# Constant products in TensorE's waits in a recurrent network of four blocks on eight cores

### Which function is being tuned?

```python
def _layernorm(x): return (x - mean(x)) / sqrt(var(x) + 1e-5)

def _time_mix(x, p):
    sx = _shift(x) - x
    mix = tanh((x + sx * p['x_maa']) @ p['tm_w1'])         # five groups of 32
    mw, mk, mv, mr, mg = einsum('nfe,fed->fnd', mix, p['tm_w2'])
    wx = x + sx * (p['w_maa'] + mw)                        # kx, vx, rx, gx alike
    ...
    w = exp(-exp(p['time_decay'] + tanh(wx @ p['td_w1']) @ p['td_w2']))
    # state = state * w + k v^T over the tokens, out = r (state + u k v^T)
    out = _wkv(r, k, v, w, p['time_first'])
    return groupnorm(out) * g @ p['Wo']

def _channel_mix(x, p):
    k = square(relu((x + sx * p['ck_maa']) @ p['cWk']))
    return sigmoid((x + sx * p['cr_maa']) @ p['cWr']) * (k @ p['cWv'])

for p in two_layers:
    x = x + _time_mix(_ln(x, p['ln1_w']), p)
    x = x + _channel_mix(_ln(x, p['ln2_w']), p)
s = _ln(x, ln_out_w)
```

### What was edited?

A helper `keep_busy` issues products of two constant tiles, 256 columns each, into a half of a PSUM bank that nothing reads. TensorE issues a fixed number of them ahead of waits: 4, 5 and 4 in each norm, 9 before token mixing, 2 before each part of each scan level, 3 before the scan's own pairs, 4 and 4 at the scan's end, and 9 before channel mixing. Nothing else changes.

```diff
--- before.py
+++ after.py
@@ -91,6 +91,12 @@
 
 def inverse_root(m, root, raised):
     return m.nc.gpsimd.tensor_tensor(root, raised, m.minus_half.broadcast_to([P, root.shape[-1]]), ALU.pow)
+
+
+def keep_busy(nc, m, bank, count):
+
+    for _ in range(count):
+        nc.tensor.matmul(m.psum[:, bank, SEQ // 2:SEQ], m.mean, m.const[:, 0:SEQ // 2], start=True, stop=True)
 
 
 def layer_norm(nc, m, src, dst, gamma=None, beta=None, tag="ln", groups=1, loads=None, gated_into=None):
@@ -120,12 +126,14 @@
         def _(pe):
             for h in range(pieces):
                 nc.tensor.matmul(ps[:, h, 0:wide], mean, piece(src, h), start=True, stop=True).then_inc(mean_ready, 1)
+            keep_busy(nc, m, 7, 4)
             for h in range(pieces):
                 pe.wait_ge(squared, h + 1)
                 for t in range(wide // P):
                     at = slice(h * wide + t * P, h * wide + t * P + P)
                     last = nc.tensor.matmul(ps[:, 2 + h, groups * t:groups * t + groups], sq[:, at], average, start=True, stop=True)
                 last.then_inc(var_ready, 1)
+            keep_busy(nc, m, 7, 5)
             for h in range(pieces):
                 pe.wait_ge(root_ready, h + 1)
                 for t in range(wide // P):
@@ -1282,6 +1291,7 @@
             out = ps[0:DECAY, banks[f], :] if f == DECAYS else ps[:, banks[f], :]
             nc.tensor.matmul(out, w(["td_w1", "Wk", None, "Wr", "Wg"][f]), mixed[f], start=True, stop=True).then_inc(projected, 1)
 
+        keep_busy(nc, m, 7, 9)
         pe.wait_ge(xxx_ready, 1)
         nc.tensor.matmul(ps[:, 0, :], w("tm_w1", 0, 4 * MIX), xxx, start=True, stop=True).then_inc(mix_product, 1)
         nc.tensor.matmul(ps[0:MIX, 1, :], w("tm_w1", 4 * MIX, MIX), xxx, start=True, stop=True).then_inc(mix_product, 1)
@@ -1407,6 +1417,7 @@
                 pe.wait_ge(done, 3)
                 pe.wait_ge(gate_ready, 1)
             for part in range(PARTS):
+                keep_busy(nc, m, 2 + 2 * ((level - 1) % 3), 2)
                 if level >= 2:
                     pe.wait_ge(r_decayed, PARTS * (level - 2) + part + 1)
                     pe.wait_ge(k_decayed, PARTS * (level - 2) + part + 1)
@@ -1425,6 +1436,7 @@
                 last.then_inc(late_product, 1)
 
 
+        keep_busy(nc, m, 3, 3)
         pe.wait_ge(done, 2)
         pe.wait_ge(r_ready, 1)
         pe.wait_ge(decay_exp, 1)
@@ -1446,10 +1458,12 @@
         for t in range(tiles - 1):
             last = nc.tensor.transpose(ps[:, 0, t * P:t * P + P], k[:, t * P:t * P + P], m.ident)
         last.then_inc(keysT_product, 1)
+        keep_busy(nc, m, 1, 4)
         pe.wait_ge(keysT_copied, 1)
         for t in range(tiles - 1):
             last = nc.tensor.matmul(ps[:, 1, t * P:t * P + P], keysT[:, t, :], v[:, t * P:t * P + P], start=True, stop=True)
         last.then_inc(fed_product, 1)
+        keep_busy(nc, m, 0, 4)
 
         pe.wait_ge(placed, last_level - by_vector)
         pe.wait_ge(masked, 1 + by_vector)
```

### What did one profiled run look like?

How to read it: one execution, slowest core, us unless ns; L and a number is a source line. 1 busy time by engine, 2 the same in 40 slices (tenths; PEclk the granted TensorE clock), 3 DMA queues, 4 the chain that set the end, 5 groups by cost and what they waited for, 6 DMA issues and landing times. The chain is left out here.

```text
span 1404.1 us, 22941 instructions; the slowest of 8 cores (1393.5 to 1404.1 us)
## 1 busy us (share of the span) xinstructions
PE 1052.8 (75%) x7584; PEld 671.5 (48%) x7584; DVE 934.6 (67%) x2295; ACT 733.1 (52%) x1972; POOL 638.6 (45%) x525
## 2 busy tenths in 40 slices
PE   5368877878777877877677776877767775889775
PEld 2135655656556556556535353433334343646542
DVE  3659789788888887985253253599999996123111
ACT  2247776777776777776321211355555554244422
POOL 0457467356565574662032131088888886000000
PEclk9569999999999999998565556655665665687876
DMA  4013112121131032011120000200000000000000
GB/s 140 3 46 107 53 27 100 44 74 57 40 95 56 20 106 64 11 45 35 40 84 1 0 1 0 103 1 1 1 1 1 1 1 0 1 0 0 1 0 8
DMA packets 15381, 48.07 MB, mean 34 GB/s; under 512 B 2592, under 2 KB 2848, under 8 KB 14112
## 3 DMA queue, kind: packets, MB, share of 16 engines
q1 hardware_dynamic: 15264, 46.61, 10.4%
HBM read 28.25 MB, written 0.26 MB: 20 GB/s over the span
## 5 line engine op out<-in xcount | busy, mean ns | idle before, releaser
L1124 POOL TENSOR_TENSOR slabs<-slabs 128x384 f32<-128x384 f32 x96 | 98.5, 1047 | 174.2 <-DVE slabs L956 174.2
L93 POOL TENSOR_TENSOR slabs<-slabs,constants 128x2 f32<-128x2 f32 (+2 forms) x29 | 22.4, 776 | 331.6 <-DVE slabs L159 152.7
L1941 POOL TENSOR_SCALAR slabs<-slabs 128x512 f32<-128x512 f32 x64 | 126.0, 1969 | 70.7 <-DVE slabs L1910 70.7
L1138 POOL TENSOR_TENSOR slabs<-slabs 128x512 f32<-128x512 f32 x96 | 123.0, 1309 | 40.8 <-DVE slabs L1017 19.1
L903 ACT ACTIVATE slabs<-slabs 128x96 f32<-128x96 f32 x384 | 137.9, 362 | 3.3 <-DVE slabs L1031 2.8
L1771 PE MATMUL psum<-constants,slabs 128*128 128x128 f32 x316 | 77.4, 395 | 81.2 <-POOL slabs L1944 76.5
L1138 POOL TENSOR_TENSOR slabs<-slabs,weights 128x512 f32<-128x512 f32 x96 | 121.7, 1296 | 34.4 <-DVE slabs L1017 18.6
L1771 PEld LDWEIGHTS psum<-constants,slabs 128*128 128x128 f32 x316 | 51.5, 198 | 120.0 <-POOL slabs L1944 106.9
L750 PE MATMUL psum<-constants,slabs 128*96 128x128 f32 x384 | 60.7, 281 | 51.0 <-POOL slabs L1124 32.2
L1910 DVE MAX8 slabs<-annex 128x8 f32<-128x272 f32 x256 | 98.6, 424 | 0.0
L1944 POOL TENSOR_TENSOR slabs<-slabs 128x512 f32<-128x512 f32 x64 | 81.3, 1270 | 5.3
(11 more groups left out here) (470 smaller groups left out, 2645.6 us busy)
## 6 DMA issues: line engine op xcount, KB each, us to landing
slabs<-slabs SPq DMA_DIRECT2D x48, 192.0 KB, 2.6
slabs<-F1A SPq DMA_DIRECT2D x3, 2176.0 KB, 9.1
annex<-F1A SPq DMA_DIRECT2D x3, 2176.0 KB, 11.3
slabs<-slabs SPq DMA_DIRECT2D x48, 128.0 KB, 2.5
slabs<-S SPq DMA_DIRECT2D x4, 645.0 KB, 7.5
slabs<-slabs SPq DMA_DIRECT2D x36, 64.0 KB, 2.1
weights<-M SPq DMA_DIRECT2D x1, 2216.0 KB, 14.0
slabs<-F1F SPq DMA_DIRECT2D x3, 580.5 KB, 5.3
```

The source lines that it names most:

```text
L1124: nc.gpsimd.tensor_tensor(own, own, scale, ALU.mult).then_inc(probs_ready, 1)
L1138: nc.gpsimd.tensor_tensor(out[:, at, :], normed[u % 2][:, side, :, :], table, ALU.mult).then_inc(rope_done, 1)
L1941: nc.gpsimd.tensor_scalar(kept[n % 2], scores[slot], tops[:, slot, TOPK - 1:TOPK], None, ALU.is_ge).then_inc(kept_ready, 1)
```

### How fast was the old version?

| | value |
|---|---|
| time, median of 3 runs | 1410.31 us (1408.05 to 1411.93) |
| span of the profiled execution, slowest core (core 1) | 1404.1 us |
| spans of the eight cores | 1393.5 to 1404.1 us |
| TensorE busy | 1052.8 us (75%) |
| VectorE busy | 934.6 us (67%) |
| ScalarE busy | 733.1 us (52%) |
| GpSimd busy | 638.6 us (45%) |
| mean granted TensorE clock, core 1 | 0.785 |

### What was predicted before the run?

TensorE was taken to fill the recurrent stretch: 86 us of work plus 94 of fillers, 180 of 192.7 us. Two layers 7 to 8 us, other norms 8, clock ramps a few: about +17, so 1427 us, range 1402 to 1452.

### Faster or slower?

New time over old: 1.0299, so slower.

The median went from 1409.88 (now of four runs) to 1455.69 us. The ratio of the times is 1.0299 (95% interval 1.0236 to 1.0362), about 42 us on 1410; it leaves out the executions in which one die ran at a lower clock, and the median does not, which is why that ratio is a little smaller than that of the medians.

What follows compares the result with a forecast made beforehand.

Steps and rivals of the forecast that it cites:

- the price of a call: Every filler call, two records of 256 columns: about 0.43 us at the full clock or 0.86 at half.
- that the clock would rise: Recurrent stretch: TensorE, granted 0.60 of its clock, kept at 2.4 GHz; its present work shrinks from 143.5 to about 86 us.
- the faster clock gives token mixing 7.7 of its 26.6 us back: Token mixing, first product to the scan's first VectorE step: regains about 7.7 of 26.6 us at the full clock.
- the scan's levels go from 1.9 to about 2.7 us each: Scan levels in each layer: from 1.9 to about 2.7 us each, 4.8 us longer over six.
- the norms: Plain norms: about 1.4 us longer each; nine calls behind the first cost token mixing's start 2.3 us; channel mixing loses nothing.
- The group norm: Norm after the scan: no term of its own in the per-layer sum of +3.7 us.
- The scan's end: End of the scan in each layer, with its 4 and 4 calls: loses 1.5 us.
- The four norms outside the layers: The other four norms: some 8 us added, more where they start at 1.2 GHz.
- The way to the other side: Whole kernel: fillers hide better in waits, full clock lasts into the attention; 1398 us; faster by over 0.3% at 0.20.

### Why the prediction failed

The prediction had the direction, slower, and missed the size: 1427 us, with 1402 to 1452 as its range, against 1455.7. It counted some 17 us of loss where the ratio says 42. The steps that failed are three terms of its sum: what token mixing regains from a faster clock, what a level of the scan costs, and what a norm with the fillers behind it costs.

**The main cause.** The fillers stand in TensorE's own queue ahead of ready products. They do raise the clock, and they cost more than it returns. With every filler cut from 256 to 128 columns, at the same places and with the granted clock still at 1.00 in most steps, the kernel took 1407.9 us instead of 1455.7, and the recurrent network 174.0 us instead of 217.2; before the change it took 180.2. Some 8 us of the difference in the totals lie in the last block, whose time differs by as much between the cores of one kernel; the 43 us of the network are three times the widest spread between its cores (173.4 to 187.0 us).

**Right: the price of a call and that the clock would rise.** A call was put at 0.43 us at 2.4 GHz; eight filler records, four calls, took 1.89 us with the tail of the last. The granted clock of the stretch went from 0.60 to 0.93. The norm's first four records took 2.05 us where TensorE had been idle for 4.68 us before them, and the same four took 1.13 us in the group norm, 1.73 us behind the busy scan. The Trainium skill, "TensorE: Matmul & The Clock Gate", section "What's actually happening", has the throttled clock as the default and activity as what releases it; the trace agrees in these two times.

**Wrong, and the largest miss: the faster clock gives token mixing 7.7 of its 26.6 us back.** From its first product to the scan's first VectorE step it took 24.2 us with the change against 26.7 before (medians of the cores), 2.5 us less. The prediction took the full clock for granted throughout, and did not ask where an open wait would stand. One did: 1.43 us, for GpSimd, in the middle of token mixing. Behind it TensorE ran at 1.2 GHz for 10 to 14 us on 15 of 16 passes (eight cores, two layers), although it was busy without a gap. With three more filler calls in that wait the stretch took 19.9 us, 6.9 less than before the change, and the kernel 1436.1 us. So the size was right for a clock that was not there. This is 10 us of the 25 missing, over two layers.

**Wrong: "the scan's levels go from 1.9 to about 2.7 us each".** The first five of the seven levels took 3.3 us each. A part, half a level, is four filler records (0.86 us), its products (0.43 us) and 0.37 us that the sum did not have. With fillers of 64 rows instead of 128, as the scan's own products have, a part took 1.31 us instead of 1.65; in the records much of the extra time stands at the places where 128-row fillers and 64-row products follow each other. From the scan's first VectorE step to the end of the levels a layer took 20.3 us instead of 11.1, 9.2 more where 4.8 were forecast. This is 9 us of the 25. Without fillers in the levels, own pairs and levels went from 23.9 to about 14.8 us a layer, though the clock there fell to 0.67: TensorE waited 2.1 us for VectorE ahead of the second level and 0.3 us ahead of the third, and then ran three levels at 1.2 GHz without a gap at 1.9 us each, against 3.3 us with fillers at 2.4 GHz. With 64-row fillers two product records ran beside the fillers. The Trainium skill, "TensorE: Matmul & The Clock Gate", section "Part 3: Packing small matmuls — row/col tiling", has products in distinct parts of the array run at the same time; the trace agrees: the scan's products lie in rows 0 to 63 and 64 to 127 in turn, and their records start in pairs 0.006 us apart.

**Undersized: the norms.** For a layer the prediction had 1.4 + 2.3 us up to token mixing and 1.4 us for the second norm with channel mixing; measured were 6.4 and 2.7 us. The second norm and the nine calls behind it took 4.1 us more with the clock at 1.00 throughout, and channel mixing gave 1.5 us back. The first norm, 0.88 over the step, took some 1.8 us longer than the second: it starts at 1.2 GHz, where its mean and first fillers cost up to double. Together 8 us of the 25 over both layers. The group norm, put at nothing, took 0.3 us more a layer. The scan's end went the other way: 1.5 us a layer longer by the prediction, 0.2 us shorter as measured, as the clock paid for its eight calls; that takes 3 us off. The four norms outside the layers were put at 8 us; with what comes behind them they are 9.7 us, of which the closing norm is 4.3. The last block's norm costs 4.3 us, and the block as a whole is no longer than before.

**The way to the other side** was that fillers hide in waits and the full clock lasts, with a time under that before, at 20%. It needs both at once, and the change has neither fully. Leaving out the fillers at the phases' edges gave 1442.9 us, with token mixing at 0.63 and token and channel mixing 5.5 us slower, so a part of the edge fillers' price buys clock; leaving out those in the scan's levels gave 1435.4 us, because the clock gave back only 4.2 us of the 18.2 that they cost.

**Still open.** On one core in one layer the clock stayed at 2.4 GHz behind the same wait of 1.44 us, on others it fell later, and an idle 1.73 us ahead of the group norm left it at 2.4 GHz. So the length of the wait does not decide alone; what else does was not tried. Nor was the 0.34 us in the levels split between going from 128 to 64 rows and products that run side by side.

### What carries over to other kernels?

A filler is priced like any product on the engine's queue: calls times duration at the clock that the stretch will have, plus what it costs where it meets products of another shape, less the wait that is left once everything speeds up. Look for every wait left open on a chain that TensorE itself paces, since one open wait of 1.4 us cost 6 us of clock behind it here. Leave out fillers where they take longer than the wait that they stand in and what the clock gives back behind them. Before more calls, try shorter ones: half the columns held nearly the same clock here.

### What did the runs show of the hardware?

- Behind an idle 1.43 us in token mixing, after 17 us at 2.4 GHz, the clock fell to 1.2 GHz on 15 of 16 passes, and 10 to 14 us of gapless work on TensorE followed at that level. Two records of 512 columns then took 2.07 us. On core 3 an idle 1.73 us later on did not bring it down. On core 1 in the second layer, where the clock stayed through the same wait, TensorE's timeline reads (start, us, line, records, idle before):

```profile
814.05 1.87 PE L1278 MATMUL psum<-slabs,annex 32*128 32x512 f32 x6
817.36 1.07 PE L1292 MATMUL psum<-slabs,annex 128*64 128x512 f32 x2 [1.44 <-POOL slabs L1357]
818.37 1.12 PE L1278 MATMUL psum<-slabs,annex 32*128 32x512 f32 x2
819.42 1.12 PE L1309 MATMUL psum<-slabs,annex 64*128 64x512 f32 x2
```

- With fillers of 128 columns the granted clock in the scan, the second norm and channel mixing was 1.00 in the median of the cores, as with those of 256. On two cores of that execution it was 0.81 in the first layer's scan.
- With 128-row fillers between 64-row products a part of a level took 1.65 us, 0.37 us more than its four filler records at 0.216 us and its products at their own pace (0.43 us) add up to. With 64-row fillers a part was 1.31 us long, within 0.02 us of the sum of the two.
